# A decoder's third expert stage routed into slots, with expert weights held in SBUF in all three expert stages

## The chip, the cores and the metric

The kernel runs on one core of a Trainium2 chip, in float32. The metric is the device time in microseconds (us) of one execution of the whole program. Engines: TensorE (PE, matmuls; PEld are its weight loads), VectorE (DVE), ScalarE (ACT), GpSimd (POOL) and SyncE (SP), whose queue issues nearly all DMAs. Indirect DMAs (a row of an SBUF tile to an address of its own) are issued by GpSimd.

## The reference

Four decoder layers act on 2048 tokens of width 256. Each adds an attention-like mixer, a cross mixer and a feed-forward part to `x` and normalises after each. Three of the feed-forward parts are mixtures of experts. The third of them, which the change is mostly about:

```python
logits = x @ gate_w.T                       # 64 experts
topv, topi = jax.lax.top_k(logits, 8)
rw = softmax(topv)                          # W: 0 but for the 8 chosen
gu = jnp.einsum('nh,eih->nei', x, gu_w)     # 64 experts, width 64 each
inter_w = silu(gu[..., :64]) * gu[..., 64:] * W[:, :, None]
out = jnp.einsum('nei,ehi->nh', inter_w, dp_w)
out = out + sigmoid(x @ sh_gate1_w.T) * shared_expert(x)
```

The first (layer 0) has 16 experts of width 176 with 4 chosen, the last (layer 3) 8 of width 176 with 2 chosen, each with a shared expert of width 352.

## The kernel before

The program runs its stages one after the other: a mixer (names `a_` and `x_`), a normalisation (`ln`), an expert or feed-forward stage (`f_`), a normalisation, and so on. A stage is a block of instructions for each engine, written out by hand in the order in which they stand in the engine's queue; engines meet by semaphores, and at a stage's end all engines wait for each other. So an engine that is late at a stage's end holds all. In the code the expert stages are called `f0`, `f2` and `f3`; in the trace the digit is left out.

**Slots** (`routed_experts`, `f0` and `f3`). The tokens are 16 tiles of 128. Routing on VectorE gives each pair of a token and a chosen expert a slot in DRAM, such that a block of 128 slots belongs to one expert. `most_blocks` blocks can be needed: 79 in `f0`, 39 in `f3`. GpSimd scatters each tile's rows, one indirect DMA for each of the K chosen experts (L885), from a row tile that ScalarE has filled (L1024, L1028). A row is the 256 values, its target and its share: 258 floats, 1032 bytes. When all rows have landed, a loop goes over the blocks. SyncE fetches the block's rows `f_xb` (L825), and its expert's weights `f_w_gu` (L818) and `f_w_d` (L819), after it has loaded the owner's number from DRAM into a register (L817). TensorE turns the rows (L944), makes gate and up (L953), turns the hidden values (L963) and projects (L971), in the order gate and up of block s, projection of s - 2, turn of the hidden of s - 1, turn of the rows of s + 2. VectorE scales the result (L1164), GpSimd scatters it to its place in `results` (L889). At the end `f_got` (L830) fetches K rows for each token, and VectorE adds them. Rings: 14 blocks of rows, 8 of weights.

Slots that no pair takes must hold zeros and a spare target. `clear_slots` (L734) writes all slots once, from SyncE's queue in the stage of the recurrence (`wkv`, `x0`), which is the stage but one normalisation ahead of `f0`.

**Dense** (`gated_experts`, `f2` alone). All 64 experts and the shared one are one gated network of 4160 columns, cut into 33 chunks of 128. For each of four blocks of 512 tokens and each chunk TensorE makes gate (`f_pg`) and up (`f_pu`, both L563), VectorE multiplies by the tokens' shares, and TensorE adds the projection to `f_py` (L580). Each step's weights are fetched by SyncE (L488, L501), three steps ahead. VectorE adds the sums to `x` (L638).

Of the kernel before, what the change touches and what calls it, by code (L numbers as in the profile page):

```python
# [14 lines left out]
P = 128  # L15
SEQ = 64
BATCH = 32
D = 256
NTOK = BATCH * SEQ
TILES = NTOK // P  # L20
KC = D // P
# [405 lines left out]
def gated_experts(nc, G, tag, d, out=None):  # L427


    W, WO = d[f"{tag}_in_w"], d[f"{tag}_out_w"]  # L430
    FT = W.shape[0]
    E = EXPERTS[tag]
    E1 = E + 1
    EW = d[f"{tag}_gate"].shape[2]
    TOP = {"f0": 4, "f2": 8, "f3": 2}[tag]
    DEEP, LAG = 3, 4
    N = NBLK * FT
    comb = nc.dram_tensor(f"{tag}_comb", (E1, NTOK), F32, kind="Internal").ap()
    with Stage(nc, tag, G.owed) as st:
        R = Route(st, E, TOP, EW)  # L440
        gate, combT = st.sb("gate", [P, KC, EW]), st.sb("combT", [E1, NTOK])
        if tag == "f0":
            NG = 4
            groups = (st.sb("gbest", [P, TILES, NG]), st.sb("cmp", [P, TILES, NG, NG]), st.sb("tie", [P, TILES, NG, NG]),
                      st.sb("rank", [P, TILES * NG]), st.sb("keep", [P, TILES * NG]), st.sb("before", [P, NG, NG]))
        ring = lambda name, shape, deep: [st.sb(f"{name}{u}", shape) for u in range(deep)]
        w_in, w_out, scale = ring("w_in", [P, 4, P], DEEP), ring("w_out", [P, D], DEEP), ring("scale", [P, BLK], DEEP)
        act_g, hidden = ring("act_g", [P, BLK], LAG + 1), ring("hidden", [P, BLK], 2)
        pg, pu = [st.ps(f"pg{u}", [P, BLK]) for u in range(2)], [st.ps(f"pu{u}", [P, BLK]) for u in range(2)]
        py = [st.ps(f"py{u}", [P, TPB, D]) for u in range(2)]  # L450
        pl = [pg[0], pu[0], pg[1], pu[1]]
        turned = [py[b // 2][0:E1, b % 2 * 2:b % 2 * 2 + 2, :] for b in range(NBLK)]
        win_in, wout_in, scale_in = ([st.sem(f"{m}{u}") for u in range(DEEP)] for m in ("w_in_here", "w_out_here", "scale_here"))
        (gate_here, before_here, scored, logits_kept, routed, comb_turned, comb_kept, comb_first, comb_rest, dve_step,
         up_made, silu_done, gated, hid_done, down_made, y_taken) = (
            st.sem(m) for m in ("gate_here", "before_here", "scored", "logits_kept", "routed", "comb_turned", "comb_kept",
                                "comb_first", "comb_rest", "step",
                                "up_made", "silu_done", "gated", "hid_done", "down_made", "y_taken"))

        def owned(j):  # L460

            cut, at = [], j * P
            while at < (j + 1) * P:
                e = min(at // WIDTH[tag], E)
                to = (j + 1) * P if e == E else min((j + 1) * P, (e + 1) * WIDTH[tag])
                cut.append((at - j * P, to - j * P, e))
                at = to
            return cut

        group_stats, eps = st.sb("group_stats", [P, TPB, 6]), st.sb("eps", [P, 1])  # L470
        mean2, gap, var, std, rstd, shift = (st.sb(m, [P, TPB]) for m in ("mean2", "gap", "var", "std", "rstd", "shift"))
        var_ready, std_ready, scaled, normed, turned_x, kept_low, kept_high, out_sent = (
            st.sem(m) for m in ("var_ready", "std_ready", "scaled", "normed", "turned_x", "kept_low", "kept_high", "out_sent"))
        tiles = lambda b: range(b * TPB, (b + 1) * TPB)
        ended = lambda i, place: i // FT - 1 if i >= FT and i % FT == LAG + place else None

        scale_need, so_far = [], [0] * DEEP
        for i in range(N):
            so_far[i % DEEP] += 16 * len(owned(i % FT))
            scale_need.append(so_far[i % DEEP])  # L480

        with nc.Block() as block:
            @block.sync
            def _(sp):
                def fetch_in(i):
                    if i >= DEEP:
                        sp.wait_ge(up_made, i - DEEP + 1)
                    sp.dma_start(w_in[i % DEEP][:, :, :], W[i % FT]).then_inc(win_in[i % DEEP], 16)  # L488

                def fetch_scale(i):  # L490
                    b, u = i // FT, i % DEEP
                    if i >= DEEP:
                        sp.wait_ge(hid_done, i - DEEP + 1)
                    for lo, hi, e in owned(i % FT):
                        sp.dma_start(scale[u][lo:hi, :], comb[e:e + 1, b * BLK:(b + 1) * BLK].to_broadcast([hi - lo, BLK])
                                     ).then_inc(scale_in[u], 16)

                def fetch_out(i):
                    if i >= DEEP:
                        sp.wait_ge(down_made, i - DEEP + 1)  # L500
                    sp.dma_start(w_out[i % DEEP][:, :], WO[i % FT]).then_inc(wout_in[i % DEEP], 16)  # L501

                sp.dma_start(gate[:, :, :], d[f"{tag}_gate"]).then_inc(gate_here, 16)
                if tag == "f0":
                    sp.dma_start(groups[5][:, :, :], d["before4"]).then_inc(before_here, 16)
                for i in range(DEEP):
                    fetch_in(i)
                    fetch_out(i)
                for i in range(DEEP, LAG):
                    fetch_in(i)  # L510
                sp.wait_ge(comb_kept, 1)
                sp.dma_start(comb[:, 0:BLK], combT[:, 0:BLK]).then_inc(comb_first, 16)
                sp.wait_ge(comb_first, 16)
                for i in range(DEEP):
                    fetch_scale(i)
                sp.wait_ge(comb_kept, NBLK)
                sp.dma_start(comb[:, BLK:NTOK], combT[:, BLK:NTOK]).then_inc(comb_rest, 16)
                for i in range(LAG, N + LAG):
                    late = i - LAG
                    if i < N:  # L520
                        fetch_in(i)
                    if late == FT:
                        sp.wait_ge(comb_rest, 16)
                    if late >= DEEP:
                        fetch_scale(late)
                        fetch_out(late)
                    b = ended(i, 9)
                    if out is not None and b is not None:
                        sp.wait_ge(normed, b + 1)
                        sp.dma_start(out[:, b * TPB:(b + 1) * TPB, :], G.x_tok[:, b * TPB:(b + 1) * TPB, :]).then_inc(out_sent, 16)  # L530
                if out is not None:
                    sp.wait_ge(out_sent, (NBLK - 1) * 16)

            @block.tensor
            def _(pe):
                def score():
                    pe.wait_ge(gate_here, 16)
                    for b in range(NBLK):
                        for t in range(b * TPB, (b + 1) * TPB):
                            at = (t % TPB) * EW  # L540
                            for k in range(KC):
                                last = pe.matmul(pl[b][:, at:at + EW], G.xT[:, k, t * P:(t + 1) * P], gate[:, k, :],
                                                 start=(k == 0), stop=(k == KC - 1))
                        last.then_inc(scored, 1)

                def turn_combine():
                    pe.wait_ge(routed, 2 if tag == "f2" else 1)
                    for b in range(NBLK):
                        for t in range(TPB):
                            last = pe.transpose(py[b // 2][0:E1, b % 2 * 2 + t // 2, (t % 2) * P:(t % 2 + 1) * P],  # L550
                                                R.combine[:, b * TPB + t, :], G.ident[:, :])
                        last.then_inc(comb_turned, 1)

                def up(i):
                    b, u, v = i // FT, i % 2, i % DEEP
                    pe.wait_ge(win_in[v], (i // DEEP + 1) * 16)
                    if i >= 2:
                        pe.wait_ge(gated, i - 1)
                    else:
                        pe.wait_ge(logits_kept, 2 * i + 2)  # L560
# [32 lines left out]
                for i in range(LAG - 1):  # L593
                    up(i)
                turn_combine()
                up(LAG - 1)
                for i in range(LAG, N + LAG):
                    if i < N:
                        up(i)
# [3437 lines left out]
```

## Time and profile before

| | |
|---|---|
| median of 3 runs (lowest to highest) | 5152.74 us (5149.97 to 5174.41) |
| profiled execution: its time, its span | 5166.98 us, 5165.2 us |
| mean granted TensorE clock | 0.907 of full |
| PE busy | 4534.7 us, 88% |
| DVE / ACT / POOL busy | 60% / 39% / 21% |
| `f0` stage, from first DMA | 347 us |
| `f2` stage | 3584 to 4307 us |
| `f3` stage | 4908 us to the end |

Busy shares are means over stages that have different limits; a stage is read by its own rows. The granted clock is the share of full speed (2.4 GHz) that TensorE was given; at 0.50 it runs at 1.2 GHz. SPq rows are times in which SyncE's queue issues a DMA or loads a register; a DMA's landing is later.

### The profile page before, as it was taken

To read this page: it belongs to the slowest core of one execution; us is meant where nothing else is said; L and a number is where in the kernel's file an instruction comes from. 1 tells how busy PE (TensorE), PEld (TensorE's weight loads), DVE (VectorE), ACT (ScalarE), POOL (GpSimd) and SP (SyncE) were. 2 spreads that over 40 slices of the span, in tenths; PEclk is the share of its full clock that TensorE was granted. 3 is DMA by queue.
4 is the path that set the end of the run, shared out by engine and by line. 5 is a ranking of instruction groups with operands and counts; after the bars stand their busy time and mean duration, and the time that the engine had idled before them with its cause. 6 is when DMAs were issued, how large, how long until landed. Compare 5 with 4: busy or idle time off the path is not lost. (4 is left out here: it accounts for less than half of the span.)

```text
span 5165.2 us, 88658 instructions
## 1 busy us (share of the span) xinstructions
PE 4534.7 (88%) x34984; PEld 3002.3 (58%) x34984; DVE 3120.3 (60%) x6085; ACT 2024.0 (39%) x2880; POOL 1067.4 (21%) x1460
## 2 busy tenths in 40 slices
PE   8437866899999999998888999995999999799876
PEld 4225643566666666666555777774555555544454
DVE  7883457688888888864534666666222224756524
ACT  3322225556556565653223555553111110334422
POOL 2325312345344344350200000000000000200022
PEclk8558977799999999998789999996999999789988
DMA  2426951222221221211100000000444442000037
GB/s 63 105 67 181 277 184 36 59 55 52 54 54 51 57 54 48 62 34 38 37 22 20 18 12 18 13 1 16 121 126 128 126 127 70 31 22 22 14 114 227
DMA packets 398049, 363.64 MB, mean 70 GB/s; under 512 B 241055, under 2 KB 294949, under 8 KB 396583
## 3 DMA queue, kind: packets, MB, share of 16 engines
q1 hardware_dynamic: 387366, 329.80, 22.7%
q0 software_dynamic: 10272, 28.16, 1.6%
q8 instruction: 282, 4.62, 0.4%
q14 instruction: 129, 1.05, 0.1%
HBM read 279.34 MB, written 74.15 MB: 68 GB/s over the span
## 5 line engine op out<-in xcount | busy, mean ns | idle before, releaser
L3515 DVE SCALAR_TENSOR_TENSOR g_y<-a_f,a_cw,g_y 128x504 f32<-128x504 f32 x714 | 490.1, 728 | 221.8 <-ACT g_y L3376 216.6
L3678 PE MATMUL a_f<-g_xT,a_w 128*128 128x512 f32 x952 | 452.5, 620 | 22.8 <-DVE g_y L3515 17.6
L662 DVE TENSOR_TENSOR f_act_g<-f_act_g,f_pu 128x512 f32<-128x512 f32 x132 | 90.7, 687 | 496.6 <-ACT f_act_g L615 496.6
L3678 PEld LDWEIGHTS a_f<-g_xT,a_w 128*128 128x128 f32 x952 | 182.4, 197 | 237.5 <-issue 228.2
L615 ACT ACTIVATE f_act_g<-f_pg 128x512 f32<-128x512 f32 x132 | 78.7, 597 | 590.1 <-PE f_pu L563 590.1
L3353 POOL TENSOR_TENSOR a_Xd<-a_Xd,a_T 128x31 f32<-128x31 f32 (+15 forms) x496 | 290.0, 585 | 38.9
L3351 POOL TENSOR_TENSOR a_T<-a_Xd,a_Nd 128x31 f32<-128x31 f32 (+15 forms) x496 | 268.2, 541 | 39.0
L563 PE MATMUL f_pg<-g_xT,f_w_in 128*128 128x512 f32 x528 | 253.4, 603 | 12.9 <-DMA f_w_in<-in_f_in_w 7.4
L563 PE MATMUL f_pu<-g_xT,f_w_in 128*128 128x512 f32 x528 | 249.5, 595 | 0.0
L580 PE MATMUL f_py<-f_w_out,f_hidden 128*128 128x256 f32 x1056 | 249.0, 379 | 0.4 <-DVE f_hidden L669 0.4
L580 PEld LDWEIGHTS f_py<-f_w_out,f_hidden 128*128 128x128 f32 x1056 | 200.6, 190 | 82.6 <-issue 62.0
L3782 PE MATMUL a_b<-a_wo,a_og 128*128 128x256 f32 x944 | 239.6, 398 | 0.0
L3795 PE MATMUL a_wide<-g_xT,a_wz 128*128 128x512 f32 x512 | 238.4, 609 | 0.4 <-issue 0.4
L2612 DVE TENSOR_REDUCE x_mx<-x_pX 128x2 f32<-128x512 f32 x256 | 165.2, 686 | 115.9 <-PE x_pX L2666 115.9
L2599 ACT ACTIVATE x_prob<-x_pS 128x1024 f32<-128x1024 f32 x128 | 131.0, 1024 | 243.0 <-PE x_pS L2679 243.0
L2666 PE MATMUL x_pX<-x_kone,g_x_tok 32*128 32x512 f32 x512 | 197.0, 704 | 24.6 <-DVE x_mx L2612 18.3
L3577 DVE SCALAR_TENSOR_TENSOR g_x_tok<-a_b,a_scale,g_x_tok 128x256 f32<-128x256 f32 x472 | 206.6, 479 | 13.9 <-PE a_b L3782 6.6
L3782 PEld LDWEIGHTS a_b<-a_wo,a_og 128*128 128x128 f32 x944 | 173.5, 194 | 28.7 <-issue 9.2
L953 PE MATMUL f_pb<-f_w_gu,f_xbT 128*128 128x352 f32 x472 | 167.6, 478 | 21.9 <-DMA f_w_d<-in_f_down 21.1
L3346 POOL MEMSET a_Xd<- 128x1024 f32 x16 | 15.2, 952 | 815.3 <-DMA a_Nd<-n_blocks 815.3
L563 PEld LDWEIGHTS f_pu<-g_xT,f_w_in 128*128 128x128 f32 x528 | 101.3, 192 | 128.2 <-issue 128.2
L3376 ACT ACTIVATE g_y<-a_f,a_cw 128x512 f32<-128x512 f32 x238 | 154.2, 679 | 24.4 <-PE a_f L3678 23.9
(574 smaller groups left out, 10011.9 us busy)
## 6 DMA issues: line engine op xcount, KB each, us to landing
f_w_gu<-in_f_gate_up SPq DMA_DIRECT2D x118, 352.0 KB, 3.5
f_w_in<-in_f_in_w SPq DMA_DIRECT2D x132, 256.0 KB, 2.8
f_scale<-f_comb SPq DMA_DIRECT2D x256, 128.0 KB, 3.2
f_w_d<-in_f_down SPq DMA_DIRECT2D x118, 192.0 KB, 4.0
f_w_out<-in_f_out_w SPq DMA_DIRECT2D x132, 128.0 KB, 2.9
a_c_row<-c_rows SPq DMA_DIRECT2D x128, 128.0 KB, 3.1
f_xb<-f_slots SPq DMA_DIRECT2D x118, 129.0 KB, 3.9
f_got<-results SPq DMA_DIRECT2D x16, 512.0 KB, 4.6
```

The source lines that it names most:

```text
L563: last = pe.matmul(out[:, :], w_in[v][:, 2 * c + k, :], G.xT[:, k, b * BLK:(b + 1) * BLK], start=(k == 0), stop=(k == KC - 1))
L580: last = pe.matmul(py[b % 2][:, t, :], hidden[u][:, t * P:(t + 1) * P], w_out[v][:, :], start=(j == 0 and t % 2 == 0), stop=(j == FT - 1), ...
L953: last = pe.matmul(pgu[i % 2], xbT[i % XTD][:, k, :], w_gu[i % WD][:, k, :], start=(k == 0), stop=(k == KC - 1))
L2612: dve.tensor_reduce(mx[:, c, 2 * pair + b, 2 * half:2 * half + 2], pX[:, b, :].rearrange("p (j n) -> p j n", j=2), AX.X, ALU.max).then_inc ...
L2666: pe.matmul(pX[:, b, :], G.x_tok[r, t, c * P:(c + 1) * P], kone[t % DEEP][r, 2 * half:2 * half + 2, :], start=True, stop=True).then_inc(z[ ...
L3351: step(pool.tensor_tensor(t3, Xd[:, 0:left, i:i + 1].to_broadcast([P, left, right]), rows(Nd[kh % 2][:, i, i + 1:HALF], left), ALU.mult))
L3353: last = pool.tensor_tensor(Xd[:, 0:left, i + 1:HALF], Xd[:, 0:left, i + 1:HALF], t3, ALU.subtract)
L3515: last = dve.scalar_tensor_tensor(out, v3(front(n, j)[:, :], SEQ)[:, :, 0:SEQ - back_by], cw[(n // NBLK) % 2][:, j, TAPS - 1 - back_by:TAP ...
L3577: last = dve.scalar_tensor_tensor(y, ybank(n, two, t)[:, h * D:(h + 1) * D], scale[:, 2 * t + h:2 * t + h + 1], y, ALU.mult, ALU.add)
L3678: last = pe.matmul(front(n, j)[:, :], w[u][:, c, j * P:(j + 1) * P], G.xT[:, c, (n % NBLK) * BLK:(n % NBLK + 1) * BLK], start=(c == 0), st ...
L3782: last = pe.matmul(ybank(n, two, t)[:, h * D:(h + 1) * D], og[:, h, t * P:(t + 1) * P], wo[(n // NBLK) % 2][:, h, :], start=True, stop=True)
L3795: last = pe.matmul(wide[:, h * BLK:(h + 1) * BLK], wz[u][:, c, h * P:(h + 1) * P], G.xT[:, c, (n % NBLK) * BLK:(n % NBLK + 1) * BLK], star ...
```

## The change

- `f2` is now made by a new function, `wide_experts`, with slots as in `f0`. Slots are given out group by group (four tiles), so that the first group's rows can be scattered while the next is being routed. Its 191 possible blocks are taken two at a time: 96 pairs. Gate and up weights of all 64 experts are fetched at the stage's start; the projection's weights of a pair's two owners are fetched in the loop, into a ring of 8 pairs. The ring of rows holds 5 pairs.
- In `f0` and `f3` gate, up and projection weights of all experts are fetched at the stage's start. TensorE loads the owners' numbers into its own registers, 16 at a time, and its matmuls take the expert's weights at an address made from the register. The ring of rows goes from 14 to 8 blocks.
- The results' rows are fetched into the row tiles, whose pitch is 258 floats, so in pieces of one row.
- `clear_slots` also writes the slots of `f2`.

```diff
-ROUTED = {"f0": (4, 2), "f3": (2, 2)}
+ROUTED = {"f0": (4, 2), "f2": (8, 1), "f3": (2, 2)}
...
-            n = len(range(u, most_blocks(tag), YRING))
-            sp.dma_start(slots.rearrange("(m u p) f -> u p m f", u=YRING, p=P)[u][:, 0:n, :], rows(G.blank[:, u, :], n)
+            sp.dma_start(slots.rearrange("(m u p) f -> u p m f", u=YRING, p=P)[u], rows(G.blank[:, u, :], slots.shape[0] // (P * YRING))
...
-    XD, WD, YD, GD, XTD, RD = 14, 8, len(G.y_sent), 4, 3, len(G.sent)
+    LOT = 16
+    XD, YD, GD, XTD, RD = 8, len(G.y_sent), 4, 3, len(G.sent)
...
-        w_gu, w_d = ring("w_gu", [P, KC, 2 * F], WD), ring("w_d", [FR, 2, D], WD)
+        w_gu, w_d = st.sb("w_gu", [P, E, KC, 2 * F]), st.sb("w_d", [FR, E, 2, D])
...
-                def fetch_w(i):
-                    u = i % WD
-                    if i >= WD:
-                        sp.wait_ge(y_made, i - WD + 1)
-                    e = sp.value_load(owner_row[0:1, i:i + 1], min_val=0, max_val=E - 1)
-                    sp.dma_start(w_gu[u][:, :, :], W_GU[bass.ds(e, 1), :, :, :].rearrange("o p k f -> p (o k) f")).then_inc(w_here[u], 16)
-                    sp.dma_start(w_d[u][:, :, :], W_D[bass.ds(e, 1), :, :, :].rearrange("o p k f -> p (o k) f")).then_inc(w_here[u], 16)
...
+                for e in range(E):
+                    sp.dma_start(w_gu[:, e, :, :], W_GU[e]).then_inc(w_here, 16)
+                    sp.dma_start(w_d[:, e, :, :], W_D[e]).then_inc(w_here, 16)
...
+                    if i % LOT == 0:
+                        lot = nc.values_load_multi_w_load_instructions(owner_row[0:1, i:i + LOT], engines=(mybir.EngineType.PE,),
+                                                                       min_val=0, max_val=E - 1,
+                                                                       skip_runtime_bounds_check_because="owners are clamped to E - 1")[1]
+                        expert.update(zip(range(i, i + LOT), lot))
...
-                        last = pe.matmul(pgu[i % 2], xbT[i % XTD][:, k, :], w_gu[i % WD][:, k, :], start=(k == 0), stop=(k == KC - 1))
+                        last = pe.matmul(pgu[i % 2], xbT[i % XTD][:, k, :], w_gu[:, bass.ds(expert[i], 1), k, :].rearrange("p o f -> p (o f)"), start=(k == 0), stop=(k == KC - 1))
...
+def wide_experts(nc, G, tag, d, out=None):
...
+    XD, DD, YD, XTD, RD, LOT, NC = 5, 8, len(G.y_sent) // 2, 3, 3, 16, 2
+    GD = RD
...
+                def fetch_d(i):
+                    u = i % DD
+                    if i >= DD:
+                        sp.wait_ge(y_made, i - DD + 1)
+                    for h in (0, 1):
+                        e = sp.value_load(owner_row[0:1, 2 * i + h:2 * i + h + 1], min_val=0, max_val=E - 1)
+                        sp.dma_start(w_d[u][half[h], :], W_D[bass.ds(e, 1), :, :].rearrange("o p f -> p (o f)")).then_inc(d_here[u], 16)
+
+                def fetch_x(i):
+                    u = i % XD
+                    if i >= XD:
+                        sp.wait_ge(y_kept, i - XD + 1)
+                    sp.dma_start(xb[u][:, :, :], slots[2 * i * P:2 * (i + 1) * P, :].rearrange("(h p) f -> p h f", p=P)).then_inc(x_here[u], 16)
...
+                for i in range(NPAIR):
+                    if i + XD < NPAIR:
+                        fetch_x(i + XD)
+                    if i + DD < NPAIR:
+                        fetch_d(i + DD)
+                for b in range(2 * (NPAIR - YD), 2 * NPAIR):
+                    sp.wait_ge(y_sent[b % (2 * YD)], y_sent_by(b))
+                for t in range(TILES):
...
+                for t in range(TILES):
+                    pool.wait_ge(indexed, t // TPB + 1)
+                    pool.wait_ge(filled, t + 1)
+                    for k in range(K):
+                        pool.indirect_dma_start(slots, bass.IndirectOffsetOnAxis(index[:, t, k:k + 1], 0), row[t % RD][:, k, :], None
+                                                ).then_inc(sent[t % RD], 16)
...
+                    for h in (0, 1):
+                        for k in range(KC):
+                            last = pe.matmul(pgu[i % 2][:, h, :], xbT[i % XTD][:, h, k, :],
+                                             w_gu[:, bass.ds(expert[2 * i + h], 1), k, :].rearrange("p o f -> p (o f)"),
+                                             start=(k == 0), stop=(k == KC - 1))
...
+                for s in range(NPAIR + 2):
+                    if is_pair(s):
+                        gate_up(s)
+                    if is_pair(s - 2):
+                        project(s - 2)
+                    if is_pair(s - 1):
+                        turn_h(s - 1)
+                    if is_pair(s + 2):
...
+                for g in range(NBLK):
+                    weigh(g)
+                    place(g)
+                    shared_hidden(g)
...
+                if tag == "f2":
+                    wide_experts(nc, G, tag, d)
+                elif tag in ROUTED:
                     routed_experts(nc, G, tag, d, out if tag == STAGES[-1] else None)
-                elif tag in EXPERTS:
```

In SyncE's queue, the stage of the recurrence, before. `f0_slots` and `f3_slots` are the slots; 20x258 are 20 blocks for a partition.

```order
L1550 DMA x0_wu<-in_x0_wu 128x4
L1552 DMA x0_vT<-in_ctxT 128x2048 x2
L728 DMA g_blank<-in_blank 128x1032
L734 DMA f0_slots<-g_blank 128x20x258 x3
L734 DMA f0_slots<-g_blank 128x19x258
L734 DMA f3_slots<-g_blank 128x10x258 x3
L734 DMA f3_slots<-g_blank 128x9x258
L1547 UNCONDITIONAL_BRANCH
```

The same place now:

```order
L1768 DMA x0_wu<-in_x0_wu 128x4
L1770 DMA x0_vT<-in_ctxT 128x2048 x2
L443 DMA g_blank<-in_blank 128x1032
L448 DMA f0_slots<-g_blank 128x20x258 x4
L448 DMA f2_slots<-g_blank 128x48x258 x4
L448 DMA f3_slots<-g_blank 128x10x258 x4
L1765 UNCONDITIONAL_BRANCH
```

Four DMAs of 48 blocks each have come in between; the branch is the stage's end.

In TensorE's queue, the block loop of `f0`, before:

```order
L953 MATMUL f0_pb<-f0_w_gu6,f0_xbT0 128x352 x2
L971 MATMUL f0_pb<-f0_w_d4,f0_hidT0 128x256 x2
L963 MATMUL f0_pb<-g_ident,f0_hid1 88x128 x2
L944 MATMUL f0_pb<-g_ident,f0_xb8 128x128 x2
L953 MATMUL f0_pb<-f0_w_gu7,f0_xbT1 128x352 x2
```

and now (ISA is a register operation, FUSED_REGOPS in the trace; here it makes an address):

```order
L685 ISA
L685 MATMUL f0_pb<-f0_w_d,f0_hidT1 128x256
L685 ISA
L685 MATMUL f0_pb<-f0_w_d,f0_hidT1 128x256
L677 MATMUL f0_pb<-g_ident,f0_hid0 88x128 x2
L651 MATMUL f0_pb<-g_ident,f0_xb1 128x128 x2
L659 TENSOR_LOAD f0_owners
L667 ISA
L667 MATMUL f0_pb<-f0_w_gu,f0_xbT1 128x352
```

The matmuls are the same; one register operation stands ahead of each that reads an expert's weights, and a load of registers ahead of every sixteenth block.

In SyncE's queue, the pair loop of `f2` now. It takes the place of one `f_w_in`, one or two `f_scale` and one `f_w_out` DMA for each chunk.

```order
L1020 DMA f2_xb2<-f2_slots 128x2x258
L1013 TENSOR_LOAD f2_owners
L1013 ISA x2
L1014 ISA
L1014 DMA f2_w_d2<-in_f2_down 64x256
L1013 TENSOR_LOAD f2_owners
L1013 ISA x2
L1014 ISA
L1014 DMA f2_w_d2<-in_f2_down 64x256
```

A pair asks for its two owners' numbers and weights one after the other.

## Rows read from the trace of the kernel before

**Rows 1.** Table of stretches: times in us, instructions, granted clock, DMA share, GB/s.
```profile
core 0: us, PE busy (x) PEld busy (x) DVE busy (x) ACT busy (x) POOL busy (x), PEclk, DMA share, GB/s
235.00:270.00 35.00, 0.00 (x0) 0.00 (x0) 34.79 (x10) 3.46 (x2) 20.06 (x6) 0.50 1.11 228
270.00:290.00 20.00, 3.51 (x16) 3.27 (x16) 19.86 (x9) 5.89 (x4) 0.00 (x0) 0.59 0.97 208
472.00:705.00 233.00, 211.30 (x948) 151.39 (x948) 95.53 (x316) 55.71 (x159) 75.81 (x79) 0.98 0.85 260
706.00:722.00 16.00, 1.37 (x7) 1.38 (x8) 11.68 (x30) 2.37 (x5) 0.00 (x0) 0.50 0.78 277
780.00:960.00 180.00, 129.29 (x602) 74.72 (x604) 127.46 (x233) 100.29 (x136) 51.52 (x90) 0.74 0.19 50
3622.00:4307.00 685.00, 676.27 (x2116) 399.90 (x2114) 183.58 (x305) 92.96 (x153) 0.00 (x0) 1.00 0.42 126
5013.00:5128.00 115.00, 102.95 (x468) 74.75 (x468) 47.15 (x156) 28.12 (x79) 37.41 (x39) 0.96 0.79 240
```

**Rows 2.** Order of time on TensorE in the block loops: start and length in us.
```profile
474.35 2.40 PE L953 MATMUL f_pb<-f_w_gu,f_xbT 128*128 128x352 f32 x4
...
483.19 0.38 PE L944 MATMUL f_pb<-g_ident,f_xb 128*128 128x128 f32 x2
483.40 1.35 PE L953 MATMUL f_pb<-f_w_gu,f_xbT 128*128 128x352 f32 x4
...
485.89 1.35 PE L953 MATMUL f_pb<-f_w_gu,f_xbT 128*128 128x352 f32 x4
...
695.63 1.35 PE L953 MATMUL f_pb<-f_w_gu,f_xbT 128*128 128x352 f32 x4
...
5017.35 2.47 PE L953 MATMUL f_pb<-f_w_gu,f_xbT 128*128 128x352 f32 x4
...
5119.22 1.45 PE L953 MATMUL f_pb<-f_w_gu,f_xbT 128*128 128x352 f32 x4 [0.34 <-DMA f_w_d<-in_f_down]
```

**Rows 3.** SyncE in the loop, and lines L817, L818 (ns min/median/max).
```profile
523.54 0.34 SPq L818 DMA_DIRECT2D f_w_gu<-in_f_gate_up  x1
524.06 0.33 SPq L819 DMA_DIRECT2D f_w_d<-in_f_down  x1
524.44 0.43 SPq L825 DMA_DIRECT2D f_xb<-f_slots  x1
526.43 0.34 SPq L818 DMA_DIRECT2D f_w_gu<-in_f_gate_up  x1
...
L817 SPq TENSOR_LOAD <-f_owners x118: 437/1107/2087, 403.1 to 5113.3; - x118
...
L818 SPq FUSED_REGOPS  x118: 42/42/47, 405.2 to 5114.7; - x118
```

**Rows 4.** Blanking on SyncE, its DMAs' sizes, and the first work after the recurrence.
```profile
221.05 55.32 SPq L734 DMA_DIRECT2D f_slots<-g_blank  x8
...
f_slots<-g_blank SPq DMA_DIRECT2D x3, 2580.0 KB, 24.3
...
f_slots<-g_blank SPq DMA_DIRECT2D x3, 1290.0 KB, 22.3
...
332.19 1.28 ACT L249 ACT_TABLE_LOAD   x1 [40.65 <-PEq L1547]
```

**Rows 5.** GpSimd's last scatter of `f0`; landing of a block's rows (last column, us).
```profile
468.37 0.96 POOL L885 DMA_INDIRECT f_slots<-f_row,f_index  x1 [0.30 <-issue]
...
f_xb<-f_slots SPq DMA_DIRECT2D x118, 129.0 KB, 3.9
```

**Rows 6.** VectorE in routing: groups of instructions of `f0`, then the order of time in `f2`.
```profile
L1117 DVE TENSOR_TENSOR f_hit<-f_hit,f_combine 128x64 f32<-128x64 f32 x16 | 3.6, 224 | 0.5
...
L399 DVE TENSOR_TENSOR f_cmp<-f_cmp,f_tie 128x256 f32<-128x256 f32 x1 | 0.4, 424 | 0.0
...
3600.70 2.13 DVE L364 MAX8 f_best<-f_logits 128x8 f32<-128x64 f32 x16
```

**Rows 7.** First fetches of results in `f0`; the last addition of `f2`.
```profile
705.64 19.25 SPq L830 DMA_DIRECT2D f_got<-results  x12
...
4306.05 1.22 DVE L638 TENSOR_TENSOR g_x_tok<-g_x_tok,f_py 128x1024 f32<-128x1024 f32 x1 [2.66 <-PE f_py L580]
```

More of the change, by code:

```diff
@@ L770, in routed_experts @@
         xb, xbT = ring("xb", [P, ROW], XD), ring("xbT", [P, KC, P], XTD)
-        w_gu, w_d = ring("w_gu", [P, KC, 2 * F], WD), ring("w_d", [FR, 2, D], WD)
+        w_gu, w_d = st.sb("w_gu", [P, E, KC, 2 * F]), st.sb("w_d", [FR, E, 2, D])
         act_g, hid, hidT = ring("act_g", [P, F], 2), ring("hid", [P, F], 2), ring("hidT", [FH, 2, P], 2)
-        yb, got = ring("yb", [P, D], YD), ring("got", [P, K, D], GD)
+        yb, got = ring("yb", [P, D], YD), [row[u][:, :, 0:D] for u in range(GD)]
         target = [st.sb(f"target{u}", [P, 1], I32) for u in range(YD)]
@@ L796, in routed_experts @@
                                 "combined"))
-        x_here, w_here, got_here = ([st.sem(f"{m}{u}") for u in range(deep)] for m, deep in (("x_here", XD), ("w_here", WD), ("got_here", GD)))
+        x_here, got_here = ([st.sem(f"{m}{u}") for u in range(deep)] for m, deep in (("x_here", XD), ("got_here", GD)))
+        w_here = st.sem("w_here")
         sent, y_sent = G.sent, G.y_sent
@@ L829, in fetch_results @@
                         sp.wait_ge(combined, t - GD + 1)
-                    sp.dma_start(got[t % GD][:, :, :].rearrange("p k f -> p (k f)"),
-                                 results[t * P * K:(t + 1) * P * K, :].rearrange("(p k) f -> p (k f)", k=K)).then_inc(got_here[t % GD], 16)
+                    sp.dma_start(got[t % GD], results[t * P * K:(t + 1) * P * K, :].rearrange("(p k) f -> p k f", k=K)
+                                 ).then_inc(got_here[t % GD], 16)
                 def store_x(b):
@@ L849, in _ @@
                 sp.wait_ge(owners_kept, 16)
-                for i in range(WD):
-                    fetch_w(i)
                 for t in range(TILES - RD, TILES):
@@ L858, in _ @@
                         fetch_x(i + XD)
-                    if i + WD < NB:
-                        fetch_w(i + WD)
                 for i in range(NB - YD, NB):
@@ L947, in gate_up @@
                 def gate_up(i):
-                    pe.wait_ge(w_here[i % WD], (i // WD + 1) * 32)
+                    if i == 0:
+                        pe.wait_ge(w_here, E * 32)
+                        pe.wait_ge(owners_kept, 16)
+                    if i % LOT == 0:
[3 more added lines that the diff above has]
+                        expert.update(zip(range(i, i + LOT), lot))
                     pe.wait_ge(xT_kept, i + 1)
@@ L970, in project @@
                     for k in range(2):
-                        last = pe.matmul(pyb[i % 2], hidT[i % 2][:, k, :], w_d[i % WD][0:FH, k, :], start=(k == 0), stop=(k == 1))
+                        last = pe.matmul(pyb[i % 2], hidT[i % 2][:, k, :], w_d[0:FH, bass.ds(expert[i], 1), k, :].rearrange("p o f -> p (o f)"), start=(k == 0), stop=(k == 1))
                     last.then_inc(y_made, 1)
@@ L982, in turn_group @@
                     last.then_inc(turned_x, 1)
+                expert = {}
                 score()
@@ L3968, in pack_experts, with targets @@
     return np.ascontiguousarray(np.concatenate(parts, axis=2)), np.ascontiguousarray(down)
+def targets(tag):
+    K = ROUTED[tag][0]
+    a = np.zeros((P, TILES, K, 2), np.float32)
+    a[..., 0] = np.transpose(np.arange(NTOK * K).reshape(TILES, P, K), (1, 0, 2))
+    return a
 def pack_routed(a, tag, gate, up, down, shared):
     E, F = gate.shape[0], gate.shape[2]
-    K = ROUTED[tag][0]
-    a[f"{tag}_targets"] = np.zeros((P, TILES, K, 2), np.float32)
-    a[f"{tag}_targets"][..., 0] = np.transpose(np.arange(NTOK * K).reshape(TILES, P, K), (1, 0, 2))
+    a[f"{tag}_targets"] = targets(tag)
     both = np.concatenate([gate, up], axis=2).reshape(E, KC, P, 2 * F)
@@ L4001, in layouts @@
     a["number"] = np.arange(P, dtype=np.float32).reshape(P, 1)
+    a["number2"] = np.ascontiguousarray(np.arange(2 * P, dtype=np.float32).reshape(2, P).T)
     I = 176
```

688 lines of the change are left out of this document (422 added, 266 removed).

## The prediction

> **What bounds the kernel now.** I read the table of stretches first, then the order of time on SyncE and TensorE, then the durations of single operations. The third expert stage (dense now, 64 experts of width 64 plus the shared one) is TensorE alone: from 3622 to 4307 us TensorE is busy 676.27 of 685 us at a granted clock of 1.00, that is 2.4 GHz [rows 1]. Nothing but fewer matmul columns or another bound can move it. The first and last expert stages are already routed; there TensorE is busy 211.30 of 233 and 102.95 of 115 us. Undisturbed, one block of 128 slots takes 2.49 us (matmuls on `w_gu` start at 483.40 and 485.89), but from the first to the last block the first stage takes 695.63 - 474.35 = 221.3 us for its 78 steps, as its last step starts at 695.63, and the last stage 5119.22 - 5017.35 = 101.9 us for 38 [rows 2]. The cause is SyncE: it sends a block's weights every 2.89 us (523.54 to 526.43), as each needs the owner's number loaded into a register, and from the end of one `f_xb` DMA (524.44 + 0.43) to the next weight DMA 1.56 us pass [rows 3]. In the stage of the recurrence before the first expert stage the slots are blanked: eight DMAs hold SyncE from 221.05 to 276.37 us, and the stage ends with its other engines at 332.1, so 56 us of slack remain [rows 4].
>
> **Step 1, blanking.** 118 blocks of 129 KB are blanked now; the order shows 20, 19, 10 and 9 blocks in a DMA before, and 4 x 20 + 4 x 48 + 4 x 10 = 312 after. The addition is 194 x 132,096 bytes = 25.6 MB. While blanking is under way the 16 DMA engines are full (share 1.11) and move 228 GB/s [rows 1]; thus 112 us. By issue time it is alike: 3 + 3 DMAs of 2580 and 1290 KB with the two smaller ones are 15.6 MB, of which SyncE passed on all in 55.3 us, that is 282 GB/s with what was still in the rings [rows 4], which gives 91 us as the low bound. I take 114. SyncE is then free at 390.5, and the barrier that closes the stage waits for it: 390.5 - 332.1 = **+58 us**, between +35 and +67 (208 GB/s, the slowest of the rows, gives 123 us). What is late next is the whole chain of stages behind it, since the barrier holds all engines.
>
> Ahead of this stands a rule. The Trainium skill, DMA: Bandwidth & Descriptors, section Specifications, has pieces of 512 bytes and more run at line rate and puts the limit to HBM of a core at about 358 GB/s; these pieces are 1032 bytes. By that limit blanking would add 71 us and the stage 16, 42 us less than the sum here. The row of full engines at 228 GB/s speaks against it.
>
> **Step 2, resident weights in the first and last stage.** They remove from SyncE's loop the register load and both weight DMAs, so `f_xb` alone is left. The weights (16 x 544 KB, 8 x 544 KB) are fetched ahead, beside the routing, whose scatters take POOL up to 468.37 us anyway [rows 5]. Without the waits the blocks run at 2.49: 78 x 2.49 = 194.2 us, 27 less; 38 x 2.49 = 94.6, 7 less. Added on TensorE's queue are, by the order, one TENSOR_LOAD for 16 blocks (median 1.107 us, up to 2.087) and one register operation ahead of each of the four matmuls with an expert's weights (42 ns on SyncE) [rows 3]. Behind the load stand the block's gate and up matmuls; the queue has up to a project and two turns ahead of it, about 1.3 us, so I count 2 us for the first and 0.7 for each of the others: 5 and 3 us. The register operations I put at nothing: TensorE's array still has work when they pass, and only if its queue runs empty there do they cost 79 x 4 x 0.09 = 28 us (42 ns and as much again between two). So **-22 and -4 us**; bounds -27 and +6, -7 and +10. Results now come in pieces of 1 KB instead of 4 KB and 2 KB: **+2 us**, 0 to 8, since at K = 4 VectorE is the slower there (it is busy 11.68 of 16 us).
>
> **Step 3, the third expert stage.** Four parts in a row.
>
> Routing: logits are there at 3600.70, as now. A group of four tiles then needs on VectorE 38 operations on 128x256 (424 ns each, 16.1 us), some 10 on 128x64 or less (224 ns, 2.2), two scans, the maxima and an exponential, with gaps: I estimate 24 us, so the first index is there at 3625 [rows 6]. Later groups (27 us each) keep ahead of POOL, which has 32 scatters a group.
>
> Scatter: 16 tiles x 8 = 128 indirect DMAs, each 0.96 us and 0.30 of issue: 1.26 us, 161 us in all [rows 5]. That is the path; the weights (8.4 MB, some 37 us at 228 GB/s) and the shared expert lie beside it. To 3786. From the last scatter (468.37) to the first block's matmul (474.35) it is 6 us [rows 2, 5]; here 2 more for the register load on TensorE and 1 for a read twice as large: 3795.
>
> The loop: 191 blocks, 96 pairs. TensorE's own work for a pair: a block of the first stage has 704 + 512 columns and four turns, and two turns pass in 0.21 us (483.19 to 483.40) [rows 2]; that leaves 2.07 us for 1216 columns, 1.7 ns each. A pair has 4 x 128 + 2 x 256 = 1024 columns (1.74 us) and five turns (0.53): 2.3 us. VectorE and ACT are below that. POOL: two indirect DMAs, 2.5 us. SyncE: `w_d` is not resident; a pair needs two numbers loaded and two DMAs, 2 x (1.56 + 0.38), and one `f_xb` of 0.43 (mean in a loop a little above): **4.3 us**. So SyncE is the bound, and TensorE is busy 55%. A second circle runs through the ring of five: a pair's rows are asked for when pair i - 5 is done; landing 3.9 us [rows 5], turns 0.5, gate and up 1.0, projection 0.9, VectorE's two scalings and the hops 1.4 (an estimate): 7.7 us for two pairs at 2.4 GHz, 3.8 a pair; at 1.2 GHz TensorE's parts double, 4.9 a pair. In a stretch where TensorE is busy 129.29 of 180 us, the clock is 0.74 of full on the mean, so half the time at 1.2 GHz [rows 1]. With 4.3 at the high and 4.8 at the low level I take 4.5. SyncE begins the loop of requests when the first pair is done (3806), 87 steps of 4.5 bring it to 4197, the last three requests to 4210, the rest of the loop to 4217, and the last results leave 8 us later, as now from 695.63 to 705.64: first fetch of results at 4226 [rows 2, 7].
>
> Combine: 2048 x 8 rows of 1 KB, 16.8 MB. The fetch of results moves 277 GB/s in its first 16 us [rows 1, 7]; with smaller pieces I take 250: 67 us, 5 for the first landing and the last sums: 4299. The stage now ends with the addition at 4306.05 + 1.22 = 4307.3 [rows 7]. So **-8 us**. Bounds: 4.3 a pair -25, 3.8 a pair -69, 4.9 a pair +27, and the scatters and results +-10.
>
> At the projection a rule speaks for less: the Trainium skill, TensorEngine Tiling (Array Packing), section Key Properties, lets tiles of 64 rows work in parallel, but a change of mode drains the engine. The first would take 0.43 us off a pair, the second adds something; the row of SyncE makes both idle, as neither is on its queue.
>
> **Sum**: +58 - 22 - 4 + 2 - 8 = **+26 us**. The profiled execution took 5166.98 us (span 5165.2), so 5193 by its own time; the runs' median is 5152.74, 14 lower, so **5179 us**, 0.5% slower. What a measurement of this kernel can tell from no change is 0.5%, 26 us.
>
> **Rivals.** (a) SyncE's blanking is passed on faster, or what it holds is less than the barrier: then +35, and with 4.3 a pair in the third stage the sum is +35 - 22 - 4 + 2 - 25 = -14: 5139. For: SyncE was rid of 15.6 MB in 55 us. Against: the engines were full. (b) Faster: the register loads pass quicker or the loop runs by the ring at 3.8 us, the third stage gains 69: -69 + 58 - 24 = -35, 5118. It decides below 4.15 us a pair. For: loads of 0.44 us exist; against: the median is 1.107. (c) The low clock stays: 4.9 a pair, +27 instead of -8: +61, 5214. For: half the stretch at 0.74; against: at 4.9 TensorE is nearly always busy, and the clock rose then in the dense stage. (d) TensorE's queue pays for the register operations, +28 and +14 in the first and last stage: +68, 5221.
>
> **Chances.** The sum above 0.56, (a) 0.14, (b) 0.08, (c) 0.13, (d) 0.09. The sum's own range is 5155 to 5200, somewhat more than half of it over +26 us. Range for 8 in 10: 5128 to 5215. Faster by over 0.5%: 0.12 (b and part of a). Within 0.5%: 0.40. Slower: 0.48.
>
> **What would show it.** Step 1: SyncE's blank DMAs end near 390 and the normalisation after the recurrence begins within 1 us of it. Step 2: blocks every 2.49 us from first to last, no wait for a weight DMA. Step 3: POOL without a gap over 0.3 us from about 3625 + 59 for 161 us; between two `f_xb` DMAs 4.3 to 4.8 us; SyncE never waits long, TensorE waits for `f_w_d` or `f_xb`; clock about 0.75. Wrong would be the sum if the recurrence ends before 370 us, or the pairs come faster than 4.15 or slower than 4.8 us.

## The result

The changed kernel takes 5102.09 us (median; 5095.08 to 5109.72) beside 5151.35 for the kernel before on the same chip: ratio 0.9895, 95% interval 0.9876 to 0.9915, so 49 us or 1.0% faster. Forecast was 5179, 8 in 10 between 5128 and 5215, with 0.12 for faster. The profiled execution took 5095.08 us (span 5093.3, mean granted clock 0.878), 72 us below that of before; by its stages (each expert stage with the normalisation ahead of it):

| stage | before, us | after, us | change | forecast |
|---|---|---|---|---|
| recurrence (blanking) | 135.5 | 179.0 | +43.5 | +58 |
| first expert stage | 412.6 | 391.9 | -20.7 | -22, results +1 |
| third expert stage | 737.1 | 674.5 | **-62.6** | **-8** |
| last expert stage | 262.5 | 261.1 | -1.4 | -4, results +1 |
| the other stages | | | -30.8 | 0 |

The first four make -41, where the forecast had +26; the medians are 49 apart. Of the last row, 16 us are the stage of the gated delta rule: 1677.4 in the profile of before, 1661.6 in this one, and 1660.5 to 1667.8 in ten other traces with the same code there, three of them of kernels made from the one before. So that part is the one execution that was profiled, not the change. The rest of the row is 5 to 8 us in each of three stages whose lengths vary as much among kernels that share their code.

The page of the kernel after (engines; traffic in 40 slices of the span; DMAs with KB and us to landing):
```profile
PE 4105.1 (81%) x34568; PEld 2799.2 (55%) x34568; DVE 3220.5 (63%) x6620; ACT 2067.1 (41%) x2995; POOL 1379.9 (27%) x1783
...
GB/s 64 100 255 149 102 133 40 54 54 54 53 54 54 53 55 54 53 49 24 53 30 20 10 18 13 11 10 5 122 114 166 163 178 125 31 22 27 10 93 116
...
f_slots<-g_blank SPq DMA_DIRECT2D x4, 6192.0 KB, 58.8
f_xb<-f_slots SPq DMA_DIRECT2D x96, 258.0 KB, 3.3
```
TensorE is busy 430 us less than before, and the span is 72 shorter: the third stage is no longer bound by it, and moves 114 to 178 GB/s in its slices (the 29th to the 33rd). The end of the recurrence stage: SyncE's blanking, its last piece, and the first work behind the barrier (in brackets idle time before, and what ended it):
```profile
220.99 154.25 SPq L448 DMA_DIRECT2D f_slots<-g_blank  x12
...
370.52 4.72 SPq L448 DMA_DIRECT2D f_slots<-g_blank  x1
375.66 1.28 ACT L249 ACT_TABLE_LOAD   x1 [84.12 <-PEq L1765]
```
The blanking ends at 375.24, and the normalisation starts 0.4 us behind it, against 332.19 in [rows 4]. The stretches, columns as in [rows 1]:
```profile
200.00:376.00 176.00, 15.17 (x64) 11.85 (x64) 126.76 (x83) 29.24 (x31) 49.11 (x20) 0.52 1.00 236
3587.00:3795.00 208.00, 48.48 (x144) 34.55 (x144) 105.53 (x323) 53.64 (x66) 128.25 (x131) 0.57 0.38 130
3795.00:4185.00 390.00, 263.06 (x1632) 198.22 (x1632) 137.46 (x480) 84.07 (x193) 184.07 (x192) 0.89 0.55 160
4185.00:4248.00 63.00, 5.91 (x24) 4.71 (x24) 52.54 (x100) 8.87 (x18) 0.00 (x0) 0.50 0.84 266
520.00:700.00 180.00, 176.90 (x837) 133.08 (x838) 83.28 (x275) 48.57 (x141) 64.91 (x68) 0.99 0.33 100
```
The third row is the loop of 96 pairs: TensorE 67% busy, clock 0.89, DMA engines 0.55. The last row is the first stage's loop: TensorE 98% busy and traffic 100 GB/s, against 260 in [rows 1].

SyncE in the loop, order of time (start and length in us):
```profile
3817.36 0.59 SPq L1020 DMA_DIRECT2D f_xb<-f_slots  x1
3818.89 1.88 SPq L1014 DMA_DIRECT2D f_w_d<-in_f_down  x2
3820.81 0.59 SPq L1020 DMA_DIRECT2D f_xb<-f_slots  x1
```
Its register loads (ns min/median/max, first and last start), as in [rows 3]:
```profile
L1013 SPq TENSOR_LOAD <-f_owners x192: 436/444/1155, 3757.9 to 4159.5; - x192
```
Waits in the loop (us in total, times, longest), SyncE's and TensorE's:
```profile
SPq L1020 <- DVE f_yb L1364: 63.6, 25, 12.3
...
PE f_pb L1120 <- DMA f_xb<-f_slots: 92.0, 70, 3.0
PE f_pb L1137 <- issue: 21.3, 11, 2.6
```
One turn of SyncE is 3.45 us (3817.36 to 3820.81), and a register load takes 0.444 us, against 1.107 in [rows 3]. From the first to the last `f_xb` (3795.90 to 4167.71) it is 3.91 us a pair on the mean (95 steps), as SyncE also waits 63.6 us for a place in the ring of five. TensorE in order of time shows why:
```profile
3856.14 0.63 PE L1120 MATMUL f_pb<-g_ident,f_xb 128*128 128x128 f32 x4 [1.22 <-DMA f_xb<-f_slots]
3856.61 1.06 PE L1137 MATMUL f_pb<-f_w_gu,f_xbT 128*128 x8
3857.60 0.70 PE L1156 MATMUL f_pb<-f_w_d,f_hidT 64*128 64x256 f32 x4
3858.23 0.33 PE L1148 MATMUL f_pb<-g_ident,f_hid 128*128 128x128 f32 x1
3859.89 0.63 PE L1120 MATMUL f_pb<-g_ident,f_xb 128*128 128x128 f32 x4 [1.33 <-DMA f_xb<-f_slots]
3862.79 2.07 PE L1137 MATMUL f_pb<-f_w_gu,f_xbT 128*128 x8 [2.28 <-issue]
```
A pair is 2.4 us of work (3856.14 to 3858.56), then TensorE waits for rows. Ahead of 3862.79 it stands still 2.28 us, for the register load of the next 16 owners, and the same eight matmuls then take 2.07 us instead of 1.06: the granted clock from 3863 to 3865 is 0.50. Waits for "issue" at this line come 11 times, the first of them ahead of the first pair.

### The profile page after: what moved, and what is told of

Read it like the earlier page. It is cut to its first block and busy times, and to the rows that moved or that the text cites. A ratio compares the mean times of both kernels' runs of the same rounds, so it can differ in the third digit from the quotient of the medians.

```text
span 5093.3 us, 89785 instructions
## 1 busy us (share of the span) xinstructions
PE 4105.1 (81%) x34568; PEld 2799.2 (55%) x34568; DVE 3220.5 (63%) x6620; ACT 2067.1 (41%) x2995; POOL 1379.9 (27%) x1783
## 3 DMA queue, kind: packets, MB, share of 16 engines
q1 hardware_dynamic: 397578, 279.71, 20.7%
## 5 line engine op out<-in xcount | busy, mean ns | idle before, releaser
L1072 POOL DMA_INDIRECT results<-f_yb,f_target x192 | 184.1, 959 | 205.6 <-DVE f_yb L1364 172.9
L3053 POOL TENSOR_SCALAR a_wo<-a_wo,a_gain 128x512 f32<-128x512 f32 x8 | 12.5, 1563 | 735.0 <-DMA a_wo<-in_a_wo 562.5
L1355 DVE TENSOR_TENSOR f_hid<-f_act_g,f_pb 128x128 f32<-128x128 f32 x96 | 27.6, 288 | 258.0 <-ACT f_act_g L1249 258.0
L1120 PE MATMUL f_pb<-g_ident,f_xb 128*128 128x128 f32 x384 | 66.0, 300 | 140.2 <-DMA f_xb<-f_slots 139.9
L596 POOL DMA_INDIRECT results<-f_yb,f_target x118 | 112.8, 956 | 211.9 <-DVE f_yb L879 209.5
L667 PE MATMUL f_pb<-f_w_gu,f_xbT 128*128 x472 | 163.3, 469 | 7.8 <-ACT f_xbT L734 4.0
L1223 ACT COPY f_xbT<-f_pb 128x512 f32<-128x512 f32 x96 | 56.2, 585 | 249.7 <-PE f_pb L1120 241.1
L4013 PEld LDWEIGHTS a_wide<-g_xT,a_wz 128*128 128x128 f32 x512 | 98.7, 194 | 99.7 <-issue 96.2
## 6 DMA issues: line engine op xcount, KB each, us to landing
f_slots<-g_blank SPq DMA_DIRECT2D x4, 2580.0 KB, 28.9
```

The lines of the kernel that those rows point to most:

```text
L667: last = pe.matmul(pgu[i % 2], xbT[i % XTD][:, k, :], w_gu[:, bass.ds(expert[i], 1), k, :].rearrange("p o f -> p (o f)"), start=(k == 0), ...
L1072: pool.indirect_dma_start(results, bass.IndirectOffsetOnAxis(target[i % YD][:, h, 0:1], 0), yb[i % YD][:, h, :], None).then_inc(y_sent[(2 ...
L4013: last = pe.matmul(wide[:, h * BLK:(h + 1) * BLK], wz[u][:, c, h * P:(h + 1) * P], G.xT[:, c, (n % NBLK) * BLK:(n % NBLK + 1) * BLK], star ...
```

## Experiments

The theory: SyncE's turn of 3.45 us is the loop's pace, made short by quick register loads; TensorE's own register loads lengthen the mean to 3.91, as five places are too few to take a stop up; the blanking costs only what SyncE is late for the recurrence's barrier. All ratios are to the kernel before. Stage lengths are from each kernel's profiled execution.

**b_blank**: the kernel before with the added blanking alone.
```
-    for tag in ROUTED:
+    for tag in ("f0", "f2", "f3"):        # n = 48 blocks a DMA for f2
```


> The kernel before, with the blanking of the third stage's 192 blocks added to the recurrence stage (four DMAs of 6192 KB between those of the first and the last stage, into a tensor nobody reads); everything else as before. Theory A (SyncE's blanking holds the barrier and costs what the two traces differ by there): normalisation after the recurrence at 376 us instead of 332, +43 us in all, ratio 1.0083. Rival B (the blanking costs more than the marker shows, because the transfers in the rings delay the first expert stage too): +55 or more. Rival C (my step 1, full engines at 228 GB/s): +58.

Measured 1.0106 (1.0084 to 1.0129), 5208.58 us, 54 more than before's 5154.13; the recurrence stage 192.4 us (+57), the first expert stage 414.6 (+2), so the cost is in the recurrence stage and not behind it, against rival B. By size it is rival C's +58, my forecast, and theory A's +43 is missed. But in seven traces with this blanking the stage is 175.2 to 192.4 us long, 177.8 in the middle, so +40 to +57, and the kernel after is nearer the short end. The two longest, this one and a_xd9's 187.5, were run on one chip, a_xd9 with the code of the kernel after in this stage; why it is longer there stays open. Here a stretch of it, columns as before:
```profile
270.00:388.00 118.00, 7.61 (x32) 6.41 (x32) 58.83 (x23) 7.42 (x4) 20.07 (x6) 0.51 1.10 240
```

**b_resident**: the kernel before with the new `routed_experts` alone.


> The kernel before, with the new routed_experts alone (weights resident in the first and last expert stage, results in 1 KB rows); the third stage stays dense and no further blanking. Theory A: first stage -20 us, last -1.5, nothing elsewhere: ratio 0.996. Rival B: the 31 us that the two profiles differ by in untouched stages are real and come with this edit: -50 us, ratio 0.990. Rival C (register operations on TensorE's queue cost): 0 or slower.

Measured 0.9939 (0.9918 to 0.9960), 5125.80; first stage 392.3, last 261.4: -20.3 and -1.1. Theory A by the stages; the median is 28 lower, 7 more than they explain, within the interval. Rival B's -50 and rival C's slower kernel are out.

**a_late**: the kernel after, with the third stage's blanking DMAs on SyncE in the slot attention stage.
```
                 for hp in range(1, HP):
                     fetch(hp)
+                    if 2 <= hp < 2 + YRING:
+                        clear_part(sp, G, "f2", hp - 2)
```


> The kernel after, with the four blanking DMAs of the third stage moved from the recurrence stage to the slot attention stage (a2), one after each of the weight fetches 2 to 5 on SyncE, where TensorE bounds and DMA is busy 2 to 8 per cent. Theory A (the blanking costs only because SyncE is late for the barrier of the recurrence): -43 us against the kernel after, 5059, ratio to before 0.982. Rival B (it takes the same time from wherever it stands, by DMA contention or because SyncE is then late with the weights): 0 to -15.

Measured 0.9848 (0.9826 to 0.9870), 5072.12: -30 against the kernel after. The recurrence stage is back at 135.7 (-43.3), the slot attention stage 775.6 (+2.8). The blanking DMAs there:
```profile
2835.67 0.33 SPq L3043 DMA_DIRECT2D a_wo<-in_a_wo  x1
2836.04 0.44 SPq L452 DMA_DIRECT2D f_slots<-g_blank  x1
2898.42 0.34 SPq L3040 DMA_DIRECT2D a_w<-in_a_w  x1
```
SyncE passes each on in 0.44 us, with one fetch of 256 KB ahead of it and the last blanking 92 us back; back to back in the recurrence one of the same size held it up to 26.9 us. The place is the cost, so theory A; of its 43 us, 13 are not in the medians. An estimate that would close the gap: a_xd9, below, ran on the same chip, at 5066.45 with a third stage 47 shorter, which puts the kernel after at 5114 there, 42 above this. The two stages behind the third are 10 and 9 us longer in this profile, and vary so (171.9 to 185.2, 400.6 to 409.3) among kernels that share their code.

**a_xd9**: the kernel after with nine places for fetched blocks, four of them in an idle row tile.


> The kernel after, with the ring of fetched blocks in the third stage's loop nine deep instead of five (the four more lie in a row tile that is idle then). Theory A (a pair costs SyncE 3.45 us; TensorE's register load for 16 blocks, every eight pairs, stops it for 2.4 us at a lowered clock after it, and the ring of five is too short to take that up): pairs every 3.45 to 3.5 us instead of 3.91, -40 us, 5062, ratio to before 0.983. Rival B (the pace is the landing of f_xb or SyncE's alone, and the slow pairs are DMA jitter): under -10. Rival C (TensorE's low clock sets the mean pace): 0.

Measured 0.9834 (0.9812 to 0.9856), 5066.45: -36; the third stage 627.1, -47.4. SyncE's waits inside the loop:
```profile
SPq L1014 <- PE f_pb L1157: 3.1, 9, 0.5
SPq L1021 <- DVE f_yb L1365: 1.2, 4, 0.4
```
SyncE hardly waits for a place, and the median turn is 3.48 us (3.37 a pair on the mean, as nine blocks are asked for before the first turn). So 3.45 is SyncE's own, and the ring made the rest.

**a_noload**: TensorE's register load only once in the third stage, so most blocks there meet the wrong experts' weights.
```
-                    if 2 * i % LOT == 0:
+                    if i and 2 * i % LOT == 0:
+                        expert.extend(expert[0:LOT])
+                    if i == 0:
```


> The kernel after, but TensorE loads the owners' registers only once in the third stage, for the first 16 blocks, and uses these sixteen experts again for all others; SyncE's loads stay. (The gate and up weights are then those of the wrong experts for most blocks.) Theory A (TensorE's register load stops it for about 2.4 us every eight pairs, and the ring of five turns that into 3.6 us): the 11 late loads gone give 11 x 3.6 = -40 us, pairs every 3.5 us, 5062. Rival B (the slow pairs come from the transfers or the clock): under -10 us.

Measured 0.9873 (0.9846 to 0.9900), 5081.88; third stage 645.9, -28.6. The waits for "issue" behind the first are gone, the clock in the loop is 0.96 instead of 0.89 and pairs come every 3.59 us. Theory A by the stage, with 2.6 us a load where I had 3.6: SyncE still waits 19.5 us in the ring. The whole kernel's interval overlaps that of the kernel after (0.9876 to 0.9915), so the size rests on the profiled stage; the same holds for the next run.

**a_splot**: SyncE too loads owners in lots of 16.


> The kernel after, but SyncE loads the owners' registers in lots of 16, as TensorE does, instead of one at a time with a bounds check; ring still five. A pair's chain on SyncE falls from 3.45 us (two loads of 0.44, two checks) to about 2.1 us. Theory A (the pace is SyncE's chain between the stops, and the ring of five stands close behind it at some 3.4): pairs at 3.7 to 3.9 us on the mean, 0 to -20 us. Rival B (SyncE alone is the bound): pairs at 3.0 or below, -80 us.

Measured 0.9871 (0.9841 to 0.9900), 5077.16; third stage 654.6 (-19.9), pairs every 3.69 us. SyncE:
```profile
L1013 SPq TENSOR_LOAD <-f_owners x12: 2031/2132/3240, 3751.9 to 4103.8; - x12
...
SPq L1023 <- DVE f_yb L1368: 148.9, 70, 5.0
```
SyncE's work fell, and it waits 148.9 us for a place. Behind SyncE's bound stands the ring's, at 3.7 with TensorE's stops in it, as A has it.

**a_all**: a_late, a_xd9 and a_splot together.


> The kernel after with three edits: third stage's blanking in the slot attention stage, ring of nine, SyncE's owners loaded in lots of 16. Theory A (SyncE's chain was the bound behind the ring): its chain 2.1 us a pair, TensorE 2.4 to 2.9 and GpSimd 2.5 are the next bounds, pairs every 2.9 to 3.1 us, loop -80 us against the kernel after, and -35 by the blanking: 4990, ratio to before 0.968. Rival B (something else holds 3.45): -75 in all, 5027, no faster than the ring and the blanking by themselves.

Measured 0.9682 (0.9657 to 0.9707), 4991.18 us: 3.2% faster than before, 2.2% than the kernel after. Third stage 605.3 (-69, theory A had -80), gate and up of successive pairs 3.15 us apart. This version beats both kernels.

**Why was the register load quick?** It takes 0.444 us here and took 1.107 in the first stage of before, where DMA was at 260 GB/s. Three runs:

**a_traffic**: one more write of 516 KB a pair, from ScalarE's queue.


> The kernel after with one more DMA a pair in the third stage's loop, 528 KB from the blank tile to a scratch tensor, issued by ScalarE; SyncE's instructions are as before. In the first stage of the kernel before, with the DMA engines 0.85 to 0.91 busy, SyncE's register loads took 1.1 us; in this loop at 0.55 they take 0.45. Theory A (a register load is slower where the DMA engines are full): DMA share 0.85 or more, SyncE's loads 0.9 to 1.2 us, pairs every 4.5 us or more, +55 us or more. Rival B (the load's time has to do with something else in that stage): loads stay at 0.45, pairs 3.9 to 4.2, 0 to +30 by the landing of f_xb alone.

Measured 0.9991 (0.9977 to 1.0006), 5145.57; third stage +40.8, DMA share 0.81 at 268 GB/s. The loads:
```profile
L1015 SPq TENSOR_LOAD <-f_owners x192: 437/466/1037, 3753.8 to 4187.9; - x192
```
Theory A misses: with engines nearly as full as in the first stage of before (0.85), loads are 0.47 us (mean in the loop 0.53). Rival B's quick loads fit; but what was added here is writes. `f_xb` lands in 3.9 us instead of 3.3, to which I put down the slower loop; that was not isolated.

**a_reads**: the same with a read of 768 KB.
```
+                        act.dma_start(row[s % 3]...[:, 0:1536],
+                                      d[f"{tag}_gate_up"][:, 6 * (s % 10):6 * (s % 10) + 6, :, :]...)
```


> The kernel after with one more DMA a pair in the third stage's loop, issued by ScalarE, as the traffic experiment before it, but a read: 768 KB of gate and up weights from HBM into a row tile that is idle then (768 KB a pair, three tiles in turn). SyncE's instructions stay. Theory A (what slows a register load is reading traffic, which was 233 GB/s in the first stage of the kernel before and about 90 in the experiment with writes): loads of SyncE 0.9 us or more, pairs 4.6 us or more, +60 us. Rival B (a load's time has nothing to do with traffic): loads 0.45 to 0.55, and the pairs slower only by f_xb's landing.

Measured 1.0218 (1.0182 to 1.0253), 5255.52; third stage 838.0, +163.5 (A had +60).
```profile
3850.00:4250.00 400.00, 226.34 (x1189) 172.81 (x1189) 98.98 (x346) 60.36 (x140) 133.28 (x139) 0.77 0.79 253
...
L1014 SPq TENSOR_LOAD <-f_owners x192: 437/492/3511, 3750.3 to 4301.2; - x192
```
At less total traffic than with the writes, the mean load in the loop is 0.99 us, some up to 3.5, while the median is 0.52: the reads come in bursts, and a load that meets one waits. The trace has it load by load: all 68 loads of over 0.8 us started 0.5 to 3.5 us behind the issue of an added read; of the 96 that started sooner or later than that, none took so long. Pairs came 5.6 us apart on the mean. Two loads of 0.55 us more are 1.1 of the 1.7 that a pair grew by; `f_xb` landed in 4.2 us and `f_w_d` in 3.6 (2.3 before), and the rest was not taken apart.

**b_less**: the kernel before with 64 KB of gate and up weights for a block instead of 352, from the ninth block on (the projections use stale weights). The expectation's figures of size were wrong; 64 KB is what it fetched.


> The kernel before, but in the first and last stage only one eighth of a gate and up weight is fetched for each block after the eighth (44 KB-pieces' worth instead of 352 KB; the projections then use stale weights). SyncE issues the same instructions. Theory A (the register loads of 1.07 us were slow because of the traffic beside them): loads fall to 0.5 to 0.7, the block's chain on SyncE from 2.89 to about 2.4, blocks come at TensorE's 2.49, first stage -20 us. Rival B (the loads are slow there for another reason): loads stay at 1.07 and blocks at 2.8 to 2.9, 0 to -5 us.

Measured 0.9945 (0.9928 to 0.9962), 5121.57; first stage 383.7, -28.9, last 255.0, -7.5.
```profile
L817 SPq TENSOR_LOAD <-f_owners x118: 436/645/2634, 400.6 to 5042.5; - x118
...
560.54 1.35 PE L954 MATMUL f_pb<-f_w_gu,f_xbT 128*128 128x352 f32 x4
...
563.03 1.35 PE L954 MATMUL f_pb<-f_w_gu,f_xbT 128*128 128x352 f32 x4
```
With the same instructions on SyncE and fewer bytes, the median load falls from 1.107 to 0.645 us and the blocks come every 2.49 us. Theory A: with a_traffic and a_reads, the load's price is a matter of what is read beside it. The added write and the added read differ in size too (516 and 768 KB a DMA), which was not varied. Whether the two meet in the memory or on the way to it was not tested.

## Why the prediction was wrong

**The step that failed** is the loop of step 3: "4.5 us a pair", measured 3.9. From the first gate matmul to the first fetch of results the forecast had 431 us (3795 to 4226); it took 383 (3802.77 to 4185.36). Its term for SyncE, "2 x (1.56 + 0.38)" and 0.43, is 4.3; measured are 2 x 1.41 + 0.63 = 3.45. The 1.56 held a register load of 1.107 us, the median of a stage that read some 233 GB/s; the new loop moves 160 in all, and the load takes 0.444. That is -1.33 us a pair; DMA issues of 0.48 and 0.59 instead of 0.33 and 0.43 give some of it back. I had weighed the row's minimum (0.437) only in rival (b), and never asked what makes a load long or short. Rival (b) is what happened, "the register loads pass quicker", at 0.08: it put the third stage at -69 and decided "below 4.15 us a pair". Of the prediction's two signs of being wrong that one came; the recurrence did not end before 370 us.

**Two errors beside it, of opposite sign.** The ring was read as 7.7 us for two pairs, 3.8 a pair; TensorE works up to four pairs between a block's turn and its projection, so the circle is of five pairs: from request to scatter 17.6 us for the sixth pair (3810.69 to 3828.32), 3.5 a pair, and 18.5 on the mean where the ring set the pace, with TensorE's stops in it (5 x 3.69 in a_splot). And TensorE's register load was counted in step 2 (5 us) but in the third stage only at the start (2 us); the eleven later ones cost 28.6 us in all (a_noload). The mean clock was 0.89, not 0.75; TensorE's 2.4 us a pair (2.3 forecast) were never the bound.

**Around the loop.** First scatter at 3627.91 (forecast 3625), last at 3793.24 (3786), mostly one every 1.27 us and 1.30 on the mean (forecast 1.26), first gate matmul at 3802.77 (3795): 8 us late in all, 3 of them as the stage began later (3587.4 against 3584.6). The fetch of results took 62.7 us, 4185.36 to 4248.02, not 73: 266 GB/s, not 250. The last request left at 4167.71 instead of 4210.

**Step 1** came out lower than its value and inside its bounds: +43.5 in the profile, +40 to +57 over seven traces, forecast +58, bounds 35 to 67. The mechanism, SyncE late for the barrier, is shown by a_late. DMA engines were full at 236 to 240 GB/s. The rule that stood against it (the Trainium skill, DMA: Bandwidth & Descriptors, Specifications, a limit near 358 GB/s) would have made it +16, by the prediction's estimate from that page; no stretch shown here comes near that rate, the fastest being 277 GB/s in [rows 1].

**Step 2** held within 3 us: -20.7 and -1.4. TensorE pays for its register loads there too, for the first one and, less, for each later one:
```profile
520.55 2.71 PE L667 MATMUL f_pb<-f_w_gu,f_xbT 128*128 x4 [2.21 <-issue]
523.05 0.63 PE L651 MATMUL f_pb<-g_ident,f_xb 128*128 128x128 f32 x2
523.48 1.63 PE L667 MATMUL f_pb<-f_w_gu,f_xbT 128*128 x4
...
560.03 0.38 PE L651 MATMUL f_pb<-g_ident,f_xb 128*128 128x128 f32 x2
561.04 1.45 PE L667 MATMUL f_pb<-f_w_gu,f_xbT 128*128 x4 [0.63 <-ACT f_xbT L734]
```
At the first load TensorE is idle 2.21 us. At each of the four later ones a block takes 3.3 and the next 2.6 us instead of 2.49, 0.9 us more (forecast 0.7), and the clock stays at 1.00 (559 to 564 us). From first to last block the stage takes 197.4 us, against 194.2 in the forecast and 194.4 in b_less. So the loads cost 2.2 us at the start and 3.6 behind it, the forecast's 5 us, and most of the 8 us by which the stage in b_less was shorter still (383.7 against 391.9). Between the loads the blocks come every 2.49 us, so the register operations ahead of the matmuls cost nothing, and rival (d) is out.

**At the projection** four matmuls of 256 columns take 0.70 us and eight of 128 take 1.06 at the same clock. That agrees with tiles of 64 rows working side by side (the Trainium skill, TensorEngine Tiling (Array Packing), Key Properties), and no drain shows beside them: pairs of work run 0.63, 1.06, 0.70, 0.33 without a gap but the waits.

## What to carry to other kernels

The price of an operation taken from another stage is the price under that stage's traffic: before a bound is built on it, look at its minimum as well as its median, and at what memory does beside it. Where one chain sets the pace with short stops elsewhere, the depth of the ring between them decides how much of each stop is lost, and four places more gave 36 us, three quarters of what the whole change had. A long run of DMAs belongs to a stage in which its queue is idle, some time apart, not ahead of a barrier.

## What the runs showed of the hardware

- A SyncE register load from HBM took 0.444 us (median) beside 160 GB/s, 0.466 with writes added (268 GB/s; mean 0.53), 0.52 with a mean of 0.99 with reads added (253 GB/s), and 1.107 in the first and last stage of before.
- Sixteen registers loaded together took 2.13 us on SyncE, 0.13 each. On TensorE the same left it idle for 2.28 us at 3862.79, after a loop in which it was 67% busy, and the granted clock was 0.50 behind it; in the first stage, where it was 98% busy, a load left it idle for 0.63 us and the clock stayed at 1.00.
- A blanking DMA of 6192 KB was passed on by SyncE in 0.44 us where the one before it had been issued 92 us earlier, and held it up to 26.9 us behind others.
